# Softmax and layer-norm steps divided and steps reordered in the first and the last stage of a four-stage attention kernel

### What does this kernel compute?

```python
# L0: H = 16, HD = 16, INNER = 1024
x = layer_norm(hidden_states, ln1_w, ln1_b)
q, k, v = x @ q_w + q_b, enc @ k_w + k_b, enc @ v_w + v_b      # each split into heads
scores = jnp.where(mask, einsum('bhqd,bhkd->bhqk', q, k) * scale, mask_value)
attn = softmax(scores)
hidden = einsum('bhqk,bhkd->bhqd', attn, v) @ cproj_w + cproj_b + hidden_states
y = layer_norm(hidden, ln2_w, ln2_b)
out = hidden + gelu(y @ fc_w + fc_b) @ proj_w + proj_b
...
# end of L2
h = layer_norm(x, ln_mlp_scale, ln_mlp_offset)
x = x + gelu(h @ w_fc1 + b_fc1) @ w_fc2 + b_fc2
# L3: NH = 32, KVH = 8, HD = 8, no layer norm ahead of q
scores = einsum('bkgld,bksd->bkgls', q, k) * scale + encoder_attention_mask
out = einsum('bkgls,bksd->bkgld', softmax(scores), v) @ Wo + bo
out = layer_norm(out + x) * gamma + beta
```

### What was edited?

`softmax_in(t)` becomes two steps, `masked(t)` (mask add) and `shifted(t)` (maximum, subtraction). The layer norm becomes two steps, `ln_statistics` and `ln_scaled`. The instructions themselves and their waits stay. The lists are then put in another order: in the first stage on GpSimd, VectorE and TensorE, in the last on VectorE and TensorE.

```diff
-    def ln_normalise(self, dve, ln, s, src, dst, n, eps=1e-5):
+    def ln_statistics(self, dve, ln, s, src, n, eps=1e-5):
...
         v.tensor_scalar(ln.ve[:], ln.mv[:, :, 1], eps, None, ALU.add).then_inc(s.ve, 1)
+
+    def ln_scaled(self, dve, ln, s, src, dst, n):
+
+        v = self.nc.vector
         dve.wait_ge(s.rstd, n + 1)
         for t in range(NP):
             v.tensor_scalar(dst[:, t, :], src[:, t, :], ln.mv[:, t, 0:1], ln.rstd[:, t:t + 1],
                             ALU.subtract, ALU.mult).then_inc(s.xn_ready, 1)
...
# first stage, GpSimd
-                (0, residual), (0, mlp_residual), (0, mlp_rstd), (2, front_rstd),
-                (1, normalise(0)), (1, normalise(1)),
-                (1, clear_following)])
+                (0, mlp_rstd), (1, residual), (3, clear_following), (2, front_rstd),
+                (0, mlp_residual), (1, normalise(0)), (1, normalise(1))])
...
# first stage, VectorE
-                (0, mlp_norm), (1, keys), (1, values(0)), (0, mlp_weighted),
-                (1, softmax_in(0)), (1, softmax_in(1)), (2, front_norm), (1, softmax_sum(0)),
-                (1, softmax_sum(1)), (2, front_weighted), (2, mask_in_place), (1, values(1)), (0, mlp_out),
-                (1, hidden)])
+                (0, mlp_norm), (0, mlp_norm_scaled), (1, keys), (0, mlp_weighted),
+                (1, values(0)), (1, masked(0)), (2, front_norm), (1, masked(1)),
+                (1, shifted(0)), (1, shifted(1)), (1, softmax_sum(0)), (1, softmax_sum(1)),
+                (1, values(1)), (2, front_norm_scaled), (2, front_weighted),
+                (2, mask_in_place), (0, mlp_out), (1, hidden)])
...
# first stage, TensorE
-                (0, mlp_up(3)), (0, mlp_down(0)), (0, mlp_down(1)), (2, front_turn),
-                (1, turn(0)), (1, turn(1)), (1, attend), (1, output)])
+                (0, mlp_up(3)), (0, mlp_down(0)), (0, mlp_down(1)), (1, turn(0)), (1, turn(1)),
+                (2, front_turn), (1, attend), (1, output)])
...
# last stage, VectorE
-                (1, softmax_in(0)), (1, softmax_in(1)), (1, softmax_sum(0)), (1, values),
-                (1, softmax_sum(1)), (2, mlp_out), (2, keys), (0, final_norm), (3, mlp_norm),
-                (3, mlp_weighted), (1, final)])
+                (1, masked(0)), (1, shifted(0)), (1, masked(1)), (1, shifted(1)),
+                (1, softmax_sum(0)), (1, values), (2, mlp_out), (1, softmax_sum(1)),
+                (0, final_norm), (2, keys), (0, final_norm_scaled), (3, mlp_norm),
+                (3, mlp_norm_scaled), (1, final), (3, mlp_weighted)])
...
# last stage, TensorE
-                (1, scores(0)), (2, mlp_up(0)), (2, mlp_up(1)), (1, values), (1, scores(1)),
-                (2, mlp_up(2)), (2, mlp_up(3)), (2, mlp_down(0)), (2, mlp_down(1)), (2, keys),
-                (1, turn(0)), (2, turn_x3), (2, queries), (1, turn(1)), (1, attend),
-                (3, mlp_turn), (1, output)])
+                (1, scores(0)), (2, mlp_up(0)), (1, scores(1)), (2, mlp_up(1)), (2, mlp_up(2)),
+                (2, mlp_up(3)), (1, values), (2, mlp_down(0)), (2, mlp_down(1)), (2, keys),
+                (2, turn_x3), (1, turn(0)), (2, queries), (1, turn(1)), (1, attend),
+                (1, output), (3, mlp_turn)])
```

More of the change, by code:

```diff
@@ L136, in ln_normalise @@
                             ALU.subtract, ALU.mult).then_inc(s.xn_ready, 1)
+    def ln_normalise(self, dve, ln, s, src, dst, n, eps=1e-5):
+        self.ln_statistics(dve, ln, s, src, n, eps)
+        self.ln_scaled(dve, ln, s, src, dst, n)
     def transpose_tiles(self, src, n):
@@ L436, in front_norm, with front_norm_scaled @@
                 dve.wait_ge(xnT_ps, i)
-                pr.ln_normalise(dve, ln, ln_s, x_in, xn, i)
+                pr.ln_statistics(dve, ln, ln_s, x_in, i)
+            def front_norm_scaled(i):
+                pr.ln_scaled(dve, ln, ln_s, x_in, xn, i)
             def front_weighted(i):
@@ L469, in values, with masked @@
                 return step
-            def softmax_in(t):
+            def masked(t):
                 def step(i):
@@ L479, in step, with shifted @@
                     ).then_inc(s_masked, 1)
+                return step
+            def shifted(t):
+                def step(i):
                     dve.wait_ge(s_masked, 2 * i + t + 1)
@@ L507, in mlp_norm, with mlp_norm_scaled @@
                 dve.wait_ge(hnT_ps, i)
-                pr.ln_normalise(dve, ln2, ln2_s, hid, hn, i)
+                pr.ln_statistics(dve, ln2, ln2_s, hid, i)
+            def mlp_norm_scaled(i):
+                pr.ln_scaled(dve, ln2, ln2_s, hid, hn, i)
             def mlp_weighted(i):
@@ L2317, in final_norm, with final_norm_scaled @@
                 dve.wait_ge(out_ready, i)
-                pr.ln_normalise(dve, lnf, lnf_s, y, yn, i, eps=1e-6)
+                pr.ln_statistics(dve, lnf, lnf_s, y, i, eps=1e-6)
+            def final_norm_scaled(i):
+                pr.ln_scaled(dve, lnf, lnf_s, y, yn, i)
             pr.staggered(dve, [
-                (1, softmax_in(0)), (1, softmax_in(1)), (1, softmax_sum(0)), (1, values),
-                (1, softmax_sum(1)), (2, mlp_out), (2, keys), (0, final_norm), (3, mlp_norm),
-                (3, mlp_weighted), (1, final)])
+                (1, masked(0)), (1, shifted(0)), (1, masked(1)), (1, shifted(1)),
+                (1, softmax_sum(0)), (1, values), (2, mlp_out), (1, softmax_sum(1)),
+                (0, final_norm), (2, keys), (0, final_norm_scaled), (3, mlp_norm),
+                (3, mlp_norm_scaled), (1, final), (3, mlp_weighted)])
         @block.tensor
```

### What did one profiled run look like?

One profiled execution on the slowest core, in us unless ns is written; L12 is line 12 of the kernel. 1 busy time (PEld: TensorE's weight loads), 2 busy tenths in 40 slices (PEclk: granted clock), 3 DMA queues, 4 the chain that ended last, 5 costly groups with the idle time before them and its releaser, 6 DMA issues. The chain is left out here.

```text
span 3877.4 us, 79378 instructions
## 1 busy us (share of the span) xinstructions
PE 3516.3 (91%) x30112; PEld 3064.4 (79%) x30112; DVE 2436.2 (63%) x4217; ACT 1458.2 (38%) x2693; POOL 1242.0 (32%) x1155
## 2 busy tenths in 40 slices
PE   5888878888886799999999999999999998999996
PEld 4777755555554699999999989999899997777775
DVE  4666647787784555556555555555555553888886
ACT  2333322433332343344433444433434432444442
POOL 1222226556653222222222222222222221333333
PEclk8999989999998899999999999999999998999998
DMA  2111110000000201121111211111211112111110
GB/s 81 32 32 35 33 54 14 22 19 16 22 16 27 71 33 32 43 65 55 33 32 37 70 45 44 32 32 60 60 44 32 32 35 62 32 43 41 30 46 18
DMA packets 174262, 151.76 MB, mean 39 GB/s; under 512 B 51712, under 2 KB 169312, under 8 KB 174048
## 3 DMA queue, kind: packets, MB, share of 16 engines
q1 hardware_dynamic: 169376, 144.49, 12.4%
q10 hardware_dynamic: 4800, 6.10, 0.5%
HBM read 121.19 MB, written 29.36 MB: 39 GB/s over the span
## 5 line engine op out<-in xcount | busy, mean ns | idle before, releaser
L1883 DVE TENSOR_TENSOR x_oT_lo<-psum,x_oT_hi 128x512 fp32r<-128x512 f32 x256 | 177.1, 692 | 259.1 <-ACT x_oT_hi L1752 259.1
L1746 ACT COPY x_pT<-psum 64x256 f32<-64x256 f32 x256 | 93.9, 367 | 621.3 <-PE psum L1989 616.6
L1674 POOL TENSOR_TENSOR x_pn<-x_sc,x_rs 128x512 f32<-128x512 f32 x128 | 134.3, 1049 | 577.2 <-DVE x_rs L1857 577.2
L1731 ACT ACTIVATE x_qT<-psum,x_bq_scaled 128x256 f32<-128x256 f32 x512 | 214.7, 471 | 161.5 <-PE psum L1911 161.5
L160 PE MATMUL psum<-l_wproj,l_act 128*128 128x256 f32 x1024 | 229.6, 382 | 29.7 <-ACT l_act L409 14.9
L1723 ACT ACTIVATE x_kT<-psum,cols 128x256 f32<-128x256 f32 x512 | 214.7, 470 | 107.9 <-PE psum L1911 106.4
L160 PEld LDWEIGHTS psum<-l_wproj,l_act 128*128 128x128 f32 x1024 | 191.9, 190 | 67.4 <-ACT l_act L2220 21.3
L2003 PE MATMUL psum<-x_pT,x_v 128*128 128x128 f32 x2048 | 238.9, 275 | 1.7 <-DVE x_pT L1876 1.7
L2003 PEld LDWEIGHTS psum<-x_pT,x_v 128*128 128x128 f32 x2048 | 234.2, 192 | 2.1 <-issue 1.9
L1842 DVE TENSOR_REDUCE x_mx<-psum 128x8 f32<-128x520 f32 x128 | 88.9, 694 | 233.3 <-PE psum L1968 233.3
L912 POOL TENSOR_TENSOR l_m<-l_rT,l_st 128x512 f32<-128x512 f32 x128 | 191.4, 1510 | 133.0 <-issue 78.9
(11 more groups left out here) (268 smaller groups left out, 9024.8 us busy)
## 6 DMA issues: line engine op xcount, KB each, us to landing
x_ctxT<-in_ctxT SPq DMA_DIRECT2D x64, 256.0 KB, 2.7
scratch<-l_outt SPq DMA_DIRECT2D x32, 256.0 KB, 2.2
l_x_in<-scratch SPq DMA_DIRECT2D x32, 256.0 KB, 2.7
l_x_res<-scratch SPq DMA_DIRECT2D x32, 256.0 KB, 3.0
x_x_in<-scratch SPq DMA_DIRECT2D x32, 256.0 KB, 2.9
cross_part<-x_outt SPq DMA_DIRECT2D x32, 256.0 KB, 2.5
x_x_res<-cross_part SPq DMA_DIRECT2D x32, 256.0 KB, 3.3
x_x_in<-cross_mid SPq DMA_DIRECT2D x32, 256.0 KB, 3.0
```

The source lines that it names most:

```text
L1674: nc.gpsimd.tensor_tensor(pn[t][:], sc[t][:, :, 0:S], rs[:, t, :].unsqueeze(2).to_broadcast([P, H, S]), ALU.mult).then_inc(p_ready, 1)
L1731: nc.scalar.activation(qT[:, h, :], bank(PS, 4 + h // 2, [2, T])[:, h % 2, :], ACT.Identity, bias=bq_scaled[:, hs, h:h + 1], scale=SCALE). ...
L1746: nc.scalar.copy(dst, src).then_inc(pT_ready[1], 1)
L1883: nc.vector.tensor_tensor(oT[1][part], bank(PS, (5, 6, 7, 0)[n], [4, P]), oT[0][part].bitcast(F32), ALU.subtract).then_inc(o_lo, 1)
```

### How long did it take before?

| | before |
|---|---|
| median of 3 runs | 3883.37 us (3878.53 to 3888.74) |
| the profiled execution's own time | 3879.32 us |
| its span | 3877.4 us |
| TensorE (PE) busy | 3516.3 us, 91% |
| VectorE (DVE) busy | 2436.2 us, 63% |
| ScalarE (ACT) busy | 1458.2 us, 38% |
| GpSimd (POOL) busy | 1242.0 us, 32% |
| 64 to 521 us (first stage): PE, DVE busy | 407.23 us, 309.02 us of 457 us |
| 3310 to 3835 us (last stage): PE, DVE busy | 482.24 us, 433.58 us of 525 us |
| one GpSimd multiply of the last stage's softmax (L2160) | 3621 ns |
| one oT copy of the last stage on ScalarE (L2214) | 585 ns |
| one y addition, one x3 addition of the last stage (L2312, L2257) | 692 ns each |
| one hT instruction of the last stage, two to a trip (L2247) | 539 ns |

### What happened to the run time?

About level: a run takes 0.32% more time than it did.

The changed kernel took 3895.57 us (median of 16 runs, 3890.4 to 3902.8) against 3883.99 us before (16 runs, 3878.53 to 3890.18). The ratio is 1.0032, 95% interval [1.0025, 1.0039]: slower by 0.25% to 0.39%. The profiled execution took 3895.07 us, with a span of 3893.2 us.

The account below looks back on a forecast made before the run. TensorE was taken to bound both stages, with only its short waits to win: about -7 us in the first and -1 us in the last gave -8 us, 3875 us, range 3853 to 3891 us.

Parts of the forecast that it names:

- The sum: Whole kernel: about -7 us in the first stage and -1 us in the last, -8 us in all, giving 3875 us.
- First stage, forecast about -7 us: First stage: reordered transposes and values copy save TensorE's wait in the attend step, over some 15 trips about -7 us.
- The attend step's 0.50 us wait for v_blk: First stage, TensorE: with the values copy ahead of the layer norm's scaling, attend no longer waits 0.50 us.
- The 0.47 us wait before the MLP's first matmul: First stage, TensorE: stays, since that matmul reuses the bank v_blk is read from and waits for the pair either way.
- a ring of 35.9 us: Last stage: chain from mask add round to the next sets the trip, about 35.9 us against 36.1; -1 us over the stage.
- The way in which the forecast let it end slower: Last stage: ring a microsecond longer through copies and semaphores, 14 us over 14 trips, 3890 us or more; slower had chance 0.15.

### Why was the prediction wrong?

The forecast was 3875 us, 8 us less than before, with a range of 3853 to 3891 us; the change cost 11.6 us (3883.99 to 3895.57 us).

**The main cause.** The new orders put two VectorE steps of the layer norms into the time in which GpSimd works, and there an instruction stands still until GpSimd's ends. In the first stage the scaling of hn (the normed input of the MLP) takes 1.67 us in place of 0.74 us, behind GpSimd's addition for xb (the residual with its bias). In the last stage the addition of eps to the final norm's variance takes 2.73 us in place of 0.17 us, behind GpSimd's second softmax multiply. With these two collisions taken away (one GpSimd step and one VectorE step moved, all else as changed) the kernel took 3871.61 us, against 3881.84 us for the kernel before on the same chip: a ratio over all runs of 0.9969, [0.9957, 0.9982]. The change as it was made has a ratio of 1.0032: so the two collisions cost some 0.6%, and the rest of the change gains some 0.3%.

- *The step that failed: durations were carried over.* The sum took each instruction at its length in the trace of before. For hn, and for the addition of eps in 15 of 16 trips, that trace showed the length with GpSimd idle. The forecast looked at what each moved step waits for and at what it frees, and never laid VectorE's new list beside GpSimd's. One row of before held the sign. These are all additions of eps of the final norm before (count, minimum, median, maximum in ns; first and last start):

```profile
L132 DVE TENSOR_SCALAR l_lnf_ve<-l_lnf_mv x16: 169/170/2734, 3352.0 to 3870.4; 128x2 f32<-128x2 f32 x16
```

The one of 2734 ns stands in the second-last trip, where the lists run out: it begins at 3853.46 us, beside a GpSimd multiply that lasts from 3852.54 to 3856.16 us.

- *First stage, forecast about -7 us: the gain was there, and a new wait in the same stage took more.* The attend step's 0.50 us wait for v_blk (the values) went, as forecast. But the move of GpSimd's residual step to behind mlp_rstd (its own part of the MLP's layer norm), which the forecast did not mention, put it beside hn: TensorE's wait for hn grew from 0.35 to 1.28 us, and the trip from 30.80 to 31.10 us. With that step moved on alone the trip is 30.17 us, 0.63 us under the kernel before, where 0.50 us was forecast. (The stage as a whole is then 10.2 us shorter by the traces, but 5.2 us of this come from its second trip, 30.47 us in place of 35.68 us, which the forecast did not have.) The 0.47 us wait before the MLP's first matmul, which the forecast let stay, came to 0.26 us, a small miss of its own.
- *Last stage, forecast a ring of 35.9 us: right for the ring, wrong for what sets the trip.* The ring ran from the mask add through the softmax, the transposes, attend, output, y and hT to the next mask add. With VectorE's keys step put back ahead of the final norm's statistics the trip is 35.89 us, and the mask add follows hT within 0.1 us. In the changed kernel another chain is longer: the addition held up by 2.56 us, then keys, the two norms, xn, and behind xn the load of the next mask, for which the first mask add waits 1.0 us. That gives 36.75 us, against 36.12 us before.
- *The way in which the forecast let it end slower* was the ring itself, made longer by copies and semaphores. The trip did grow, but not for that reason, and not through TensorE's order: with TensorE's old order of the last stage beside VectorE's new one the kernel took 3926.61 us, with trips of 38.24 us and more.
- *The sizes agree to a few microseconds.* By this pair of traces 4.0 us went to the first stage with its end and 6.9 us to the last; other traces with the same orders in a stage put the first at some 1 to 4 us and the last at 6.5 to 10.4 us. The end of the first stage, where no other trip hides it, holds 2.9 of the 4.0: there the scaling of hn takes 1.66 us behind GpSimd's other addition (that of the MLP's residual and its bias), and TensorE, idle for 4.70 us in place of 3.80 us, comes back at a lower granted clock. The trips' gain and loss in that stage nearly cancel, since the second trip takes 31.39 us in place of 35.68 us.

What the runs do not show: what makes the instruction stand still inside the chip. They show that it begins at its time, ends with GpSimd's instruction in the last stage to 0.02 us, and that moving either engine's instruction away ends it.

The Trainium skill says, in "SBUF — State Buffer", section "Who interferes with whom", that VectorE and GpSimd share a pair of SBUF ports: "Whoever issues first gets the shared pair for the whole instruction; the other fully blocks (not throttle)." It names tensor_scalar, which can enter a two-port mode, and an instruction with two SBUF inputs beside a GpSimd instruction that reads SBUF. The traces agree with the blocking in both cases: 2.73 us for the addition as tensor_scalar, and 2.73 us for it as an addition of two SBUF tiles. In which mode the tensor_scalar ran, no run here shows.

### What carries over to other kernels?

When a step list is put in a new order, lay the lists of VectorE and GpSimd side by side in time, and look for a short VectorE addition or scaling from SBUF to SBUF inside a long GpSimd instruction: here it cost what was left of the GpSimd instruction (2.6 us for an addition of two numbers in each partition), and all that stood behind it on VectorE came later. Reductions and statistics from SBUF to SBUF were not held up here. Keep apart the instructions that are, where they lie on the chain that sets the trip, and leave the collision where nobody waits: the first stage's xn scaling takes 1.82 us in place of 0.74 us under a multiply, and TensorE does not wait for it. In the trace of before, look not only at the usual length of an instruction but at its longest one, and afterwards for an instruction whose duration, not its wait, has grown.

### What did the runs show of the hardware that was not expected?

The hold-up counts as busy time: VectorE's busy time rose from 2436.2 to 2492.9 us with the same 4217 instructions, while the rows name no wait for it. What was not held up beside GpSimd: the statistics and their aggregate, the reciprocals of the first stage (0.25 us each, beside a multiply or not), the reduction for the sum (2.27 us at 3610.41 us, where a multiply that began at 3608.22 us had 1.43 us to go), and, with keys put first, the eight keys instructions that read PSUM (3.61 us beside the multiply, 3.70 us behind it in the changed kernel).

TensorE's clock differed at the end of the first stage. First the MLP's first 32 matmuls there, in the kernel before and then in the changed one (start, duration):

```profile
526.68 8.52 PE L635 MATMUL psum<-l_h2T,l_wfc 128*128 128x256 f32 x32 [1.18 <-DVE l_h2T L513]
...
529.09 10.08 PE L654 MATMUL psum<-l_h2T,l_wfc 128*128 128x256 f32 x32 [1.18 <-DVE l_h2T L531]
```

Windows of the kernel before and then of the changed one, over the turn of hn (its transposes) and these matmuls (window; length, busy us of PE, PEld (weight loads), DVE, ACT, POOL with counts; granted clock; DMA share, GB/s):

```profile
518.00:527.00 9.00, 3.21 (x34) 2.35 (x24) 3.62 (x10) 1.87 (x2) 1.96 (x2) 0.95 0.00 0
527.00:536.00 9.00, 8.20 (x32) 6.62 (x31) 0.00 (x0) 3.27 (x8) 0.00 (x0) 0.86 0.01 2
```

```profile
519.00:529.00 10.00, 3.41 (x37) 2.35 (x27) 4.52 (x10) 1.87 (x2) 1.93 (x2) 0.79 0.00 0
529.00:540.00 11.00, 10.08 (x32) 8.11 (x32) 0.00 (x0) 3.30 (x8) 0.00 (x0) 0.73 0.01 1
```

After the longer idle time the same 32 matmuls took 10.08 us in place of 8.52 us, at a granted clock of 0.73 in place of 0.86 of full speed in these windows, a mix of its two levels (1.2 and 2.4 GHz). The hold-up of 0.92 us, the 1.56 us of these matmuls and 0.46 us in the turn of hn (1.09 us in place of 0.63 us) make the 2.9 us. The clock's part of it is not fixed: in the other five traces, with the same 4.70 us of idle time, the 32 matmuls took from 8.87 to 10.11 us. No run took the hold-up away at this place alone, so that the one brought the other is only argued.
